# One gelu per chunk from a common ring, two copies on VectorE, the first batch's second half in an empty bank, items placed anew

**Trace summary.** How to read it: one execution, slowest core, us unless ns; L and a number is a source line. 1 busy time by engine, 2 the same in 40 slices (tenths; PEclk the granted TensorE clock), 3 DMA queues, 4 the chain that set the end, 5 groups by cost and what they waited for, 6 DMA issues and landing times.

```text
span 2179.6 us, 47206 instructions
## 1 busy us (share of the span) xinstructions
PE 2040.2 (94%) x20438; PEld 849.8 (39%) x20438; DVE 1828.5 (84%) x2349; ACT 2011.6 (92%) x1428; POOL 1905.6 (87%) x600
## 2 busy tenths in 40 slices
PE   5667779999999999999999999999999999999887
PEld 1113234343434444343444434343443434344453
DVE  6787888989989898998989899898989889898521
ACT  5999999999999999999999999999999999999211
POOL 7999999999999999999999999999999999999000
PEclk9999999999999999999999999999999999999998
DMA  4002514152332516142251514224152523315250
GB/s 184 1 25 38 104 30 91 46 101 56 67 75 40 93 40 107 50 83 65 39 98 31 108 50 83 69 45 102 30 94 49 93 64 57 81 35 98 52 100 10
DMA packets 561359, 146.32 MB, mean 67 GB/s; under 512 B 531072, under 2 KB 548608, under 8 KB 560640
## 3 DMA queue, kind: packets, MB, share of 16 engines
q1 hardware_dynamic: 561152, 143.30, 32.6%
HBM read 88.15 MB, written 46.73 MB: 62 GB/s over the span
## 4 chain that ended last, share of the span: by engine, by line
PE 50%; ACT 34%; POOL 5%; DVE 5%; issue 4%; DMA 2%; SPq 0%; POOLq 0%; DVEq 0%
ACT zv L822 16%; ACT zp L822 14%; PE W L1050 12%; PE LB L947 11%; PE LD L947 10%; POOL zp L507 5%; PE W L1014 4%; PE W L1062 3%; PE W L1037 3%; PE W L990 2%; PE PD L990 2%; ACT hid L851 2%; DVE zv L596 1%; PE PD L904 1%; PE PA L904 1%
## 5 line engine op out<-in xcount | busy, mean ns | idle before, releaser
L596 DVE SCALAR_TENSOR_TENSOR zv<-pair,relR,PA 128x992 f32<-128x992 f32 (+7 forms) x1008 | 1187.1, 1214 | 24.0 <-PE LB L947 22.5
L507 POOL TENSOR_TENSOR zp<-dsub,pair 128x2016 f32<-128x2016 f32 (+8 forms) x272 | 984.5, 3638 | 67.0 <-DVE dsub L574 38.1
L822 ACT ACTIVATE zp<-zp 128x1856 f32<-128x1856 f32 (+8 forms) x512 | 916.2, 1789 | 14.1 <-POOL zp L507 13.3
L822 ACT ACTIVATE zv<-zv 128x1856 f32<-128x1856 f32 (+8 forms) x512 | 915.5, 1788 | 0.1
L947 PE MATMUL LD<-zp,ctr 128*32 128x496 f32 (+7 forms) x4032 | 520.5, 580 | 38.5 <-ACT th L827 20.0
L947 PE MATMUL LB<-zv,ctr 128*32 128x496 f32 (+7 forms) x4032 | 522.5, 581 | 23.5 <-ACT zv L822 20.6
L507 POOL TENSOR_TENSOR zp<-pair,dsub 128x2048 f32<-128x2048 f32 (+7 forms) x128 | 475.8, 3717 | 12.3 <-PE LD L947 12.3
L507 POOL TENSOR_TENSOR zp<-dshift,pair 128x2032 f32<-128x2032 f32 (+6 forms) x112 | 414.8, 3703 | 29.6 <-PE LD L947 28.6
L1050 PE MATMUL W<-hid,h1t 128*128 128x512 f32 x512 | 248.0, 614 | 1.2 <-ACT hid L851 0.7
L1050 PE MATMUL W<-hid,h2t 128*128 128x512 f32 x512 | 242.6, 610 | 0.0
L947 PEld LDWEIGHTS LD<-zp,ctr 128*32 128x32 f32 x4032 | 113.1, 110 | 292.3 <-issue 184.8
(11 more groups left out here) (114 smaller groups left out, 1788.6 us busy)
## 6 DMA issues: line engine op xcount, KB each, us to landing
band<-band_scratch SPq DMA_DIRECT2D x128, 512.0 KB, 4.7
band_scratch<-ev SPq DMA_DIRECT2D x128, 256.0 KB, 3.7
dshift<-dsub SPq DMA_DIRECT2D x16, 512.0 KB, 4.3
band_scratch<-logit SPq DMA_DIRECT2D x4, 1152.0 KB, 13.1
shift_buf<-gmax SPq DMA_DIRECT2D x32, 130.0 KB, 2.4
xTp<-in_xT SPq DMA_DIRECT2D x16, 256.0 KB, 4.6
xTv<-shift_buf SPq DMA_DIRECT2D x16, 256.0 KB, 3.4
xTv<-in_xT SPq DMA_DIRECT2D x16, 256.0 KB, 2.6
```

Source lines behind the costliest of these rows:

```text
L507: pool.tensor_tensor(o, first_in, second_in, ALU.subtract).then_inc(zp_ready, 1)
L596: ins = dve.scalar_tensor_tensor(out=z[:, i, :, 0:w], in0=pair_at(par, BOND, lag, [[T, 2], [1, w]]), scalar=relR[:, 63 - lag:64 - lag], in ...
L822: act.activation(z, z, ACT.Gelu, bias=0.0, scale=sign).then_inc(g_ready, 1)
```

**Old kernel.**

| | us |
|---|---|
| time, median of three (2182.89 to 2183.53) | 2183.16 |
| profiled execution, its own time | 2181.3 |
| its span | 2179.6 |
| TensorE matmul busy | 2040.2 (94%) |
| ScalarE busy | 2011.6 (92%) |
| GpSimd busy | 1905.6 (87%) |
| VectorE busy | 1828.5 (84%) |
| mean granted TensorE clock | 0.986 of full |

**Task.**

```python
disp, val = x @ W_disp, x @ W_val                 # per head: 16 and 8 columns
strain = disp_win - disp[:, :, :, None, :]        # 64 lags of every row
bond = gelu(strain @ W_strain + rel_emb @ W_pos) @ W_bond
damage = sigmoid(gelu(strain @ W_dmg + b_dmg) @ W_dmg_out + b_dmg_out)
weights = softmax(where(cmask, bond - 10.0 * damage, -inf))
x = layernorm(x + (weights * val_win summed over the lags) @ W_cproj)
h = silu(x @ w1) * (x @ w2)
h = gelu(h @ h1); h = gelu(h @ h2)
x = layernorm(x + h @ w3)
```

**Modification.**

`zv` and `zp` become one tile `zz` of four slots, each with a bond and a damage half, and one activation with scale -1 covers both halves. The bond differences therefore change their sign, as do three in four of the damage differences; every fourth damage chunk had its own sign before. On GpSimd the second chunk of each group of four reads the shifted copy `dshift` too, as the first did. `copy_max` and `y_transposed` move from ScalarE to VectorE. For the first batch the second damage projection goes to the bank `LB`. Five of the first loads are issued by ScalarE. The tables of places and of banks are new; the largest shifts are in the MLP, whose last items come about eight half chunks later.

```diff
-ZV_RING, ZP_RING = 4, 4
+RING = 4
...
 PE_MLP = {
-    "yT": V2 + 23, "gate0": V2 + 24, "up0": V2 + 24, "gate1": V2 + 26, "up1": V2 + 26, "gate2": V2 + 32,
-    "up2": V2 + 32, "gate3": V2 + 36, "up3": V2 + 36, "h1_0": V2 + 42, "h1_1": V2 + 46, "h1_2": V2 + 51,
-    "h1_3": V2 + 58, "h2_0": V2 + 63, "h2_1": V3 + 7, "h2_2": V3 + 12, "h2_3": V3 + 15, "mlpout": V3 + 18,
+    "yT": V2 + 29, "gate0": V2 + 31, "up0": V2 + 31, "gate1": V2 + 33, "up1": V2 + 33, "gate2": V2 + 37,
+    "up2": V2 + 37, "gate3": V2 + 44, "up3": V2 + 44, "h1_0": V2 + 47, "h1_1": V2 + 55, "h1_2": V2 + 63,
+    "h1_3": V3 + 2, "h2_0": V3 + 7, "h2_1": V3 + 12, "h2_2": V3 + 14, "h2_3": V3 + 23, "mlpout": V3 + 26,
...
-PE_BLOCK = [V1 + 38, V1 + 39, V1 + 43, V1 + 46, V1 + 57, V1 + 60, V2 + 7, V2 + 7]
-PE_PROJ = [-STEP + 38, -STEP + 52, -STEP + 58, -STEP + 59]
+PE_BLOCK = [V1 + 41, V1 + 42, V1 + 47, V1 + 47, V1 + 55, V1 + 55, V2 + 1, V2 + 4]
+PE_PROJ = [-STEP + 43, -STEP + 48, -STEP + 56, -STEP + 56]
...
 ACT_AT = {
-    "tanh": [8, 19, 24, 33, 40, 48, 56, V1 + 1], "copy_max": V1 + 15, "exp": V1 + 23, "yT": V2 + 25,
-    "gate": [V2 + 26, V2 + 29, V2 + 36, V2 + 41], "h1": [V2 + 46, V2 + 53, V2 + 59, V3 + 2],
-    "h2": [V3 + 13, V3 + 15, V3 + 20, V3 + 22],
+    "tanh": [8, 17, 24, 32, 40, 48, 57, V1 + 1], "exp": V1 + 28, "gate": [V2 + 33, V2 + 37, V2 + 41, V2 + 46],
+    "h1": [V3 + 0, V3 + 1, V3 + 3, V3 + 9], "h2": [V3 + 13, V3 + 16, V3 + 20, V3 + 26],
 }
 DVE_AT = {
-    "combine": [12, 21, 28, 36, 45, 52, 59, V1 + 5],
-    "group_max": [V1 + 5, V1 + 5, V1 + 5, V1 + 5, V1 + 6, V1 + 7, V1 + 8, V1 + 9], "lag_max": V1 + 16,
-    "subtract": [V1 + 20, V1 + 20, V1 + 20, V1 + 20, V1 + 22, V1 + 23, V1 + 23, V1 + 24],
-    "evict_a": [V1 + 27, V1 + 32, V1 + 34, V1 + 40], "evict_b": [V1 + 29, V1 + 33, V1 + 38, V1 + 40],
-    "normalise": [V1 + 55, V2 + 17], "residual": V2 + 19, "norm1": V2 + 25,
-    "gate": [V2 + 30, V2 + 33, V2 + 39, V2 + 45], "mlp_residual": V3 + 26, "norm2": V3 + 28,
-    "copy_a": [-STEP + 63, -STEP + 63], "copy_d": [-STEP + 54, -STEP + 63], "proj": [-STEP + 46, -STEP + 58],
-    "values": [V1 + 34, V1 + 58],
+    "combine": [14, 21, 30, 37, 46, 55, 63, V1 + 5],
+    "group_max": [V1 + 5, V1 + 5, V1 + 5, V1 + 5, V1 + 7, V1 + 8, V1 + 9, V1 + 10], "lag_max": V1 + 15,
+    "subtract": [V1 + 28, V1 + 29, V1 + 29, V1 + 29, V1 + 29, V1 + 30, V1 + 30, V1 + 31],
+    "evict_a": [V1 + 35, V1 + 38, V1 + 42, V1 + 46], "evict_b": [V1 + 36, V1 + 38, V1 + 42, V1 + 46],
+    "normalise": [V1 + 55, V2 + 14], "residual": V2 + 18, "norm1": V2 + 19,
+    "gate": [V2 + 37, V2 + 41, V2 + 47, V2 + 51], "mlp_residual": V3 + 33, "norm2": V3 + 35,
+    "copy_a": [-STEP + 63, -STEP + 63], "copy_d": [-STEP + 52, -STEP + 62], "proj": [-STEP + 51, -STEP + 62],
+    "values": [V1 + 32, V1 + 61], "copy_max": V1 + 24, "yT": V2 + 35,
 }
 SCALE_AT = [9, 12, 15, 19, 23]
 SCALE_LAG = 3
-POOL_AT = {"rstd1": V2 + 22, "rstd2": V3 + 28}
+POOL_AT = {"rstd1": V2 + 19, "rstd2": V3 + 34}
...
-        zv = sb("zv", [P, ZV_RING, 2048])
-        zp = sb("zp", [P, ZP_RING, 2048])
+        zz = sb("zz", [P, RING, 2, 2048])
...
             load(wvec[:, 2:3], col(b_dmg))
-            load(wvec[:, 3:19], W_strain)
-            load(wvec[:, 19:35], W_dmg)
             load(wdt, W_dispT.rearrange("(a p) c -> p a c", p=P))
-            load(wposr[:, :], W_pos)
-            load(relt[:, :], relT)
             load(xTp[:, :], xT[:, 0:T])
-            load(boraw[:, :], col(b_dmg_out).partition_broadcast(P).rearrange("p a b -> p (a b)"))
 
...
-                        sp.wait_ge(zp_ready, NCH * it - 3)
+                        sp.wait_ge(zp_ready, NCH * it - 2)
...
-                    wait(pool, g_used, NACT * (it if c >= ZP_RING else it - 1) +
-                         ACT_INDEX[(DMG, (c - ZP_RING) % NCH)] + 1)
+                    wait(pool, g_used, NACT * (it if c >= RING else it - 1) + ACT_INDEX[(DMG, (c - RING) % NCH)] + 1)
                     n = 2 - first
                     run = 2 * T - 8 * g
                     later = pair_at(par, DMG, 8 * g + v + 4 * first, [[4, n], [1, run]])
-                    if v == 0 and g > 0:
+                    if v < 2 and g > 0:
                         pool.wait_ge(dshift_in, 16 * (it + 1))
                         near = dshift[:, 2:2 + run]
                     else:
                         near = dsub[par][:, :, :].rearrange("p f t -> p (f t)")[:, 0:run]
                     now = near.unsqueeze(1).to_broadcast([P, n, run])
-                    o = zp[:, c % ZP_RING, 2 * T * first:].rearrange("p (i x) -> p i x", x=2 * T)[:, :, 0:run]
-                    first_in, second_in = (later, now) if v == 3 else (now, later)
-                    pool.tensor_tensor(o, first_in, second_in, ALU.subtract).then_inc(zp_ready, 1)
+                    o = zz[:, c % RING, DMG, 2 * T * first:].rearrange("p (i x) -> p i x", x=2 * T)[:, :, 0:run]
+                    pool.tensor_tensor(o, later, now, ALU.subtract).then_inc(zp_ready, 1)
...
                 dve.wait_ge(proj_ready, 4 * b + i + 1)
-                dve.tensor_copy(pair_row(buf, DMG, 1 - i), PD[:, :]).then_inc(d_copied, 1)
+                bank = LB if b == 0 and i == 1 else PD
+                dve.tensor_copy(pair_row(buf, DMG, 1 - i), bank[:, :]).then_inc(d_copied, 1)
 
             def copy_d(b, buf, i):
 
-                dve.tensor_scalar(dsub[buf][:, 1 - i, :], PD[:, :], cols[:, 2:3], None, ALU.add).then_inc(dsub_ready, 1)
+                bank = LB if b == 0 and i == 1 else PD
+                dve.tensor_scalar(dsub[buf][:, 1 - i, :], bank[:, :], cols[:, 2:3], None, ALU.add).then_inc(dsub_ready, 1)
...
-                        wait(dve, g_used, NACT * (it if c >= ZV_RING else it - 1) +
-                             ACT_INDEX[(BOND, (c - ZV_RING) % NCH)] + 1)
-                    z = zv[:, c % ZV_RING, :].rearrange("p (i f t) -> p i f t", i=2, f=2)
+                        wait(dve, g_used, NACT * (it if c >= RING else it - 1) + ACT_INDEX[(BOND, (c - RING) % NCH)] + 1)
+                    z = zz[:, c % RING, BOND, :].rearrange("p (i f t) -> p i f t", i=2, f=2)
                     lag = 8 * g + v + 4 * i
                     ins = dve.scalar_tensor_tensor(out=z[:, i, :, 0:w], in0=pair_at(par, BOND, lag, [[T, 2], [1, w]]),
                                                    scalar=relR[:, 63 - lag:64 - lag], in1=PA[:, :, 0:w],
-                                                   op0=ALU.add, op1=ALU.add)
+                                                   op0=ALU.subtract, op1=ALU.subtract)
...
-                    dve.tensor_scalar(pair_row(buf, BOND, half), PA[:, half, :], -1.0, None,
-                                      ALU.mult).then_inc(a_copied, 1)
+                    dve.tensor_copy(pair_row(buf, BOND, half), PA[:, half, :]).then_inc(a_copied, 1)
...
+                def copy_max(b):
+                    ready(b, "maxTT")
+                    dve.tensor_copy(maxrow[:, 0:T], W[BANK["maxTT"]][0:H, :]).then_inc(w_free[BANK["maxTT"]], 1)
...
+                def y_transposed(b):
+                    ready(b, "yT")
+                    dve.tensor_copy(yT, W[BANK["yT"]][:, :]).then_inc(w_free[BANK["yT"]], 1)
...
-                def gelu(kind, c):
-                    ring, size, made = ((zv, ZV_RING, zv_ready), (zp, ZP_RING, zp_ready))[kind]
-                    act.wait_ge(made, NCH * it + c + 1)
-                    z = slot_rows(ring, c, size, c)
-                    sign = -1.0 if kind == DMG and c % 4 == 3 else 1.0
-                    act.activation(z, z, ACT.Gelu, bias=0.0, scale=sign).then_inc(g_ready, 1)
+                def gelu(c):
+                    g, v, w, first = chunk_parts(c)
+                    act.wait_ge(zp_ready, NCH * it + c + 1)
+                    act.wait_ge(zv_ready, NCH * it + c + 1)
+                    z = zz[:, c % RING, :, 2 * T * first:].rearrange("p k (s t) -> p k s t", t=T)[:, :, :, 0:w]
+                    act.activation(z, z, ACT.Gelu, bias=0.0, scale=-1.0).then_inc(g_ready, 1)
...
-                def copy_max(b):
-                    ready(b, "maxTT")
-                    act.activation(maxrow[:, 0:T], W[BANK["maxTT"]][0:H, :], ACT.Copy).then_inc(w_free[BANK["maxTT"]], 1)
-
...
-                def y_transposed(b):
-                    ready(b, "yT")
-                    act.activation(yT, W[BANK["yT"]][:, :], ACT.Copy).then_inc(w_free[BANK["yT"]], 1)
 
...
                 for k in range(NSLOT):
                     if exists(it, 0):
-                        gelu(DMG, k)
+                        gelu(k)
                     others(2 * k)
-                    if exists(it, 0):
-                        for c in bonds_of(k):
-                            gelu(BOND, c)
                     others(2 * k + 1)
...
-                    pe.wait_ge(dsub_ready, 2 * b + 1)
+                    if b == 0:
+                        bank = LB[:, :]
+                    else:
+                        pe.wait_ge(dsub_ready, 2 * b + 1)
...
```

(56 more changed lines are left out.)

**Predicted.** The prediction took ScalarE to bound the kernel, with GpSimd just under it. From 2183 us it took 46 for 15 batches and 3 at the start, and added 2 at the end: 2136 us, range 2112 to 2160.

**Effect.** Change in run time: +1.5%.

The changed kernel takes 2214.45 us (median of three, 2213.36 to 2217.34) against 2183.16 us. The ratio is 1.0146, with a 95% interval from 1.0123 to 1.0169. The change made the kernel 31 us slower, where 47 us less were forecast.

A forecast was written before the change was run, and what follows sets the result against it.

The forecast's parts named there:

- ScalarE sets the pace: In the steady state ScalarE was claimed to be the limit, at 125.7 us a batch against GpSimd's 119.1 and VectorE's 114.3.
- ScalarE would need 121.7 us a batch: ScalarE's work per batch after the change: 3.0 us less from merged gelus, 1.0 us less from the two moved copies.
- The term for the merge: One activation for bond and damage on ScalarE: 0.1 us saved each, 32 fewer a batch, 3.0 us a batch.
- Some of the gain would be lost in waits: Close engines and a four-slot ring were to leave the steady state at 122.6 us a batch, 3.1 us less.
- The start, 3 us off: Before the second damage projection, the empty bank and loads on another queue were to save 3 us.
- The end, 2 us more for the MLP items placed later: Behind the last batch, MLP items placed later were to add some 2 us.
- GpSimd and VectorE as close seconds: Per batch, GpSimd was to need 121.5 us, just under ScalarE, and VectorE about 115.7 us.
- The strongest way to the other side: Contractions start only after the longer gelu, TensorE frees slots too late for GpSimd: 126.2 us a batch, about 2190; slower 0.08.

**Why the prediction was wrong.**

The main cause: TensorE, and not ScalarE, set the pace of the kernel before, so work taken from ScalarE bought nothing; and the one long gelu behind the exponent, with the new order of items, made TensorE wait 2.1 us in every batch. In the kernel before TensorE was busy 124.92 of a batch's 125.70 us. With the exponent and its table loads left out there, ScalarE had 5.8 us a batch less to do, and the period stayed at 125.7 us. That it was TensorE which held it there is read from its busy time and from ScalarE's waits for it; no run took work from TensorE in the kernel before. Of the 33 us between the profiled executions, the batches up to the last one cost 27.3 us and the end 9.1, and the start gave 3.3 back.

- "ScalarE sets the pace", read from 125.7 us of ScalarE work a batch: this step failed. ScalarE's work was 125.3 us in a settled batch, and TensorE's 124.9. Both engines were full. The prediction set down TensorE's 94% as "little room" and then left it out of the sum. I estimate that at best 0.8 us a batch was to be had, what TensorE stood idle, and not 3.1.
- ScalarE would need 121.7 us a batch: close, with two misses that cancel in part. It is busy 122.0 us after, but it came from 125.3 and not 125.7, so it lost 3.3 us a batch where 4.0 were reckoned. The term for the merge was right: 0.10 us a chunk is what the late, undisturbed chunks gain (3.23 to 3.13 us from gelu to gelu). The Trainium skill's "ScalarE: Activation LUTs", What ACT_TABLE_LOAD costs, gives 186 ns and 0.833 ns an element for such an activation, of which neighbours overlap by about 93 ns. By that I estimate 1705 ns at 1824 elements and starts 1.61 us apart; the trace agrees, with 1718 ns and 1.61 us.
- Some of the gain would be lost in waits, which gave 122.6 us a batch: that loss was far too small, since the period rose to 128.0. TensorE's idle time grew from 0.8 to 2.2 us a batch, and in six of twelve batches its clock was at 1.2 GHz for some 3.5 us after the wait, which costs about 1.6 us (128.6 against 127.0). With that one gelu split into its halves, the wait fell from 2.09 to 0.45 us and the lower clock behind it was gone. Seven of twelve batches took 125.9 to 126.1 us, and the kernel took 2201.7 us. So that gelu's length accounts for 12 to 13 of the 31 us in the total, and for 2 us in each undisturbed batch. In the kernel with the split, stops of TensorE at the banded product cost some 15 us that the changed kernel did not lose there.
- The start, 3 us off: right, 3.3 us. The loads on a second queue and the empty bank bring the first gelu from 22.8 to 19.5 us.
- The end, 2 us more for the MLP items placed later: mis-sized, 9.1 us. The last batch's gelus take 3 us more, as in the others. Behind the last chunk stand 176 matmuls of the two hidden layers instead of 164, 12 at 0.43 us or 5.1 us, of the 5.5 us that this stretch grew.
- GpSimd and VectorE as close seconds: they did not come to set the pace. In a batch of 127.0 us they are busy for 119.5 and 114.8 us, and they wait for TensorE to free slots (GpSimd 83.6 us in the middle 1600 us).
- The strongest way to the other side, TensorE freeing slots too late behind the longer gelu, at 126.2 us a batch: its first half is what happened, TensorE's start only at the end of the longer gelu. But the time was lost on TensorE itself, which had none to spare, and not by a late GpSimd, and the period was 128.0. Slower had been given 8%.

What the parts do alone: the merge in the old order took 2275.3 us, and the new order with separate gelus 2255.2. Together they took 2214.5, so the new order did repair most of the merge's harm, but with TensorE idle for only 0.8 us a batch before, filling its waits could not have brought more than that. With a quarter of the hidden layers' matmuls left out of the changed kernel it took 2174.6 us: 6.8 us a batch less for TensorE, and only 2.4 us off the period. Its idle time rose to 5.0 us a batch, and it was at the lower clock for 5.4 us a batch instead of 1.7. So the handover behind the exponent and the clock that falls with it take over once TensorE's sum of work is smaller.

Open is what stops TensorE for 2.2 to 2.4 us at the banded product in three of the twelve settled batches of the kernel with the split gelu. Each such stop began 0.4 to 0.5 us after a 16 KB packet of the instruction queue set out, and ended 1.5 to 1.7 us after it landed, which points to late instructions; no run tests it.

**What to carry to other kernels.**

Before a saving on one engine is counted, take every engine's busy time in one settled period, not as a share of the span: two engines within 1% of it, as TensorE and ScalarE here (124.9 and 125.3 of 125.7 us), may both be limits, and the cheapest test is to leave out a large piece of one's work and see whether the period moves. A merge of two instructions into one saves a fixed cost, but hands over its first result later, so look for the place where the consumer has the least stock, here behind a long operation with two table loads, and leave the merge out there. To fill a gap of an engine that works in order, work has to come from behind the gap; what already stood ahead of it fills nothing.

**What the runs showed of the hardware that was not expected.**

- TensorE's granted clock fell to 1.2 GHz (0.54 of full in a stretch of 3.5 us) right after an idle time of 2.1 us, in six of twelve settled batches and not in the six others with the same idle time; in the latter it stayed at 1.00. In the kernel before, with 0.8 us of idle time a batch in short pieces, it did not fall in any settled batch.
- Changing between matmuls of 32 and of 128 columns' width costs 0.094 to 0.116 us each time, about 6 us for the 57 changes in a batch of 125.7. All delays between matmuls come to some 11.3 us.
- A gelu of two halves in one activation took 3376 ns in the mean where two took 3577; back to back only 0.10 us of that was to be had, since neighbours overlap.
